# Attention and feed-forward on Trainium2: projection work mixed in from step 5 instead of step 8, and one PSUM tile for the feed-forward product

### What is the reference?

```python
def attn(x):
    keys    = x @ triu(Wk).T
    queries = x @ tril(Wq).T
    values  = x @ Wv.T                      # 16 heads of 64
    dot = einsum('bqhs,bkhs->bhqk', queries, keys) / 8
    out = einsum('bhqk,bkhs->bqhs', softmax(dot), values)
    return out @ Wu.T + bu
def ffn(x):
    pooled = x.reshape(..., 1024 // 64, 64).sum(axis=-2)
    return x @ weight.T + pooled @ disha
x = x + layernorm(attn(layernorm(x)))
x = x + layernorm(ffn(layernorm(x)))
```

### What does the change do?

`FILL_START`, the first step of a unit in which fillers are issued, goes from 8 to 5; how many thunks are issued in a step is the number left divided by the steps left, rounded up. In `ph34` of the second sequence, the feed-forward product of the odd row tiles goes to `psS1`, as that of all others does, and no longer to `psM`.

```diff
-        FILL_START = 8
+        FILL_START = 5
...
-        def psF(tc):
-            if bn == NB and tc % 2 == 1:
-                return psM, "psM"
-            return psS[1], "psS1"
-
         def s6(tc):
             j = tc % 2
-            pf, pfk = psF(tc)
             transpose_to_lnxt(lnb[j], f"lnb{j}", tc, f"p3b{b}t{tc}")
             for half in range(2):
                 for dc in range(NDC):
-                    p.op("pe", lambda e, half=half, dc=dc, pf=pf: e.matmul(
-                        pf[:, half * 512:(half + 1) * 512],
+                    p.op("pe", lambda e, half=half, dc=dc: e.matmul(
+                        psS[1][:, half * 512:(half + 1) * 512],
...
         def s78a(tc):
-            pf, pfk = psF(tc)
...
-            p.op("act", lambda e, pf=pf: e.activation(
-                fti[:], pf[:, :], AF.Identity, accum_out=fam3["sx"][j][:]),
-                reads=[pfk], writes=[fky, fk(fam3, "sx", j)],
+            p.op("act", lambda e: e.activation(
+                fti[:], psS[1][:, :], AF.Identity, accum_out=fam3["sx"][j][:]),
+                reads=["psS1"], writes=[fky, fk(fam3, "sx", j)],
...
-            p.op("act", lambda e, pf=pf: e.activation(
-                pf[:, :], pf[:, :], AF.Square, accum_out=fam3["sq"][j][:]),
-                reads=[pfk], writes=[pfk, fk(fam3, "sq", j)],
+            p.op("act", lambda e: e.activation(
+                psS[1][:, :], psS[1][:, :], AF.Square, accum_out=fam3["sq"][j][:]),
+                reads=["psS1"], writes=["psS1", fk(fam3, "sq", j)],
```

More of the change, by code:

```diff
@@ L742, in s6 @@
                         reads=[("lnxt", tc)] + [("slotB", half * 4 + k) for k in range(4)],
-                        writes=[pfk],
+                        writes=["psS1"],
                         tag=f"p4b{b}t{tc}f{half}_{dc}")
```

### What did one profiled run look like?

One profiled execution on the slowest core, in us unless ns is written; L12 is line 12 of the kernel. 1 busy time (PEld: TensorE's weight loads), 2 busy tenths in 40 slices (PEclk: granted clock), 3 DMA queues, 4 the chain that ended last, 5 costly groups with the idle time before them and its releaser, 6 DMA issues.

```text
span 2365.6 us, 28860 instructions; the slowest of 8 cores (2347.8 to 2365.6 us)
## 1 busy us (share of the span) xinstructions
PE 1675.4 (71%) x8793; PEld 619.7 (26%) x8793; DVE 664.6 (28%) x1515; ACT 1497.0 (63%) x1821; POOL 166.3 (7%) x324
## 2 busy tenths in 40 slices
PE   1358888888888654677764688888888875567773
PEld 1232332322222221123332232232322322113231
DVE  3441111122222323134554211111111113123544
ACT  3337877777777553556662577777787773555554
POOL 0000000000101000000000000000010000000000
PEclk9969999999998776788876798899999986879887
DMA  3330000001111112124553200000000002112443
GB/s 116 125 99 12 12 18 12 18 25 40 43 31 44 56 51 83 38 102 171 169 193 105 61 13 17 13 18 16 14 18 12 17 15 80 42 56 89 157 160 143
DMA packets 51592, 148.06 MB, mean 63 GB/s; under 512 B 14193, under 2 KB 15857, under 8 KB 51442
## 3 DMA queue, kind: packets, MB, share of 16 engines
q1 hardware_dynamic: 31986, 91.41, 12.3%
q0 software_dynamic: 19456, 54.81, 6.5%
HBM read 108.17 MB, written 33.82 MB: 60 GB/s over the span
## 4 chain that ended last, share of the span: by engine, by line
PE 47%; ACT 21%; issue 13%; DVE 11%; DMA 5%; ACTq 1%; DVEq 0%; SPq 0%; POOLq 0%; POOL 0%
ACT pt L509 11%; PE psS L499 10%; PE psM L520 5%; PE psO L520 5%; PE psM L423 4%; PE psO L525 4%; PE psM L525 4%; PE psM L454 3%; PE psO L423 2%; PE psO L454 2%; ACT fbuf L537 2%; PE psS L659 2%; PE psS L737 2%; PE psO L262 2%; DVE wc L249 2%
## 5 line engine op out<-in xcount | busy, mean ns | idle before, releaser
L509 ACT ACTIVATE pt<-psS 128x1024 bf16<-128x1024 f32 x1024 | 1027.3, 1023 | 493.6 <-PE psS L504 408.3
L504 PE MATMUL psS<-qf,kf 64*128 64x512 bf16 x1024 | 425.1, 415 | 0.0
L499 PE MATMUL psS<-qf,kf 64*128 64x512 bf16 x1024 | 424.9, 415 | 0.0
L520 PE MATMUL psO<-pt,vp 128*65 128x512 bf16 x512 | 210.7, 411 | 108.4 <-ACT pt L509 99.9
L520 PE MATMUL psM<-pt,vp 128*65 128x512 bf16 x512 | 211.1, 412 | 105.8 <-ACT pt L509 99.7
L262 PE MATMUL psO<-idn_s,wc 128*128 128x128 bf16 x464 | 60.9, 305 | 248.5 <-DVE wc L249 153.0
L499 PEld LDWEIGHTS psS<-qf,kf 64*128 64x128 bf16 x1024 | 95.5, 93 | 470.9 <-issue 470.8
L525 PE MATMUL psM<-pt,vp 128*65 128x512 bf16 x512 | 210.7, 412 | 0.0
L525 PE MATMUL psO<-pt,vp 128*65 128x512 bf16 x512 | 210.4, 411 | 0.0
L737 PE MATMUL psS<-slotB,lnxt 128*128 128x512 bf16 x384 | 121.9, 488 | 57.1 <-ACT lnxt L367 55.8
L659 PE MATMUL psS<-slotA,aofm 128*128 128x512 bf16 x512 | 128.2, 396 | 16.7 <-ACT psS L682 11.5
(11 more groups left out here) (117 smaller groups left out, 1912.2 us busy)
## 6 DMA issues: line engine op xcount, KB each, us to landing
xt<-x SPq DMA_DIRECT2D x64, 512.0 KB, 4.6
rbsb<-rrd POOLq DMA_DIRECT2D x128, 128.0 KB, 2.9
xp<-xt POOLq DMA_DIRECT2D x32, 512.0 KB, 3.4
xt<-xp SPq DMA_DIRECT2D x32, 512.0 KB, 3.4
out<-xt POOLq DMA_DIRECT2D x32, 512.0 KB, 2.9
wraw<-wu SPq DMA_DIRECT2D x16, 512.0 KB, 3.9
wraw<-wf SPq DMA_DIRECT2D x16, 512.0 KB, 4.1
fbuf<-x SPq DMA_DIRECT2D x16, 512.0 KB, 5.5
```

Of the source, the lines that this page charges most:

```text
L499: p.op("pe", lambda e: e.matmul(psS[sp][:, 0:512], kf[par][0:64, kc * 128:(kc + 1) * 128], qf[par][0:64, q0:q0 + 512], start=True, stop=Tr ...
L504: p.op("pe", lambda e: e.matmul(psS[sp][:, 512:1024], kf[par][64:128, kc * 128:(kc + 1) * 128], qf[par][64:128, q0:q0 + 512], start=True, ...
L509: p.op("act", lambda e: e.activation(pt[sp][:, :], psS[sp][:, :], AF.Exp, scale=SCALE), reads=[PSS[sp]], writes=[f"pt{sp}"], tag=f"u{uidx} ...
L520: p.op("pe", lambda e: e.matmul(psA[0:65, 0:512], vp[par][:, kc * 130:kc * 130 + 65], pt[sp][:, 0:512], start=(kc == 0), stop=(kc == KCN - 1),
```

### How long did it take before?

| what | value |
|---|---|
| median of 3 runs | 2371.0 us (2368.47 to 2432.8) |
| profiled execution, its time | 2367.15 us |
| its span on the slowest core | 2365.6 us |
| TensorE matmul busy | 1675.4 us (71%) |
| ScalarE busy | 1497.0 us (63%) |
| of that the exponentials, L509 | 1027.3 us, 1023 ns each |
| ScalarE idle before L509 | 493.6 us |
| VectorE busy | 664.6 us (28%) |
| mean granted TensorE clock, 8 cores | 0.859 to 0.883 |

### What was expected?

ScalarE's exponentials were taken to pace a unit's first eight steps, TensorE the last eight. Fillers' waits less spreading's gain, 0.65 us mean over 56 units, add 36 us to the 2371 us before: 2407 us, range 2378 to 2438.

### Faster or slower?

The kernel now needs 1.9% more time.

With the change the kernel takes 2413.82 us (median of 10 runs, 2411.13 to 2429.96) against 2371.26 us before (10 runs). The ratio is 1.0192, with a 95% interval of 1.0172 to 1.0212: slower by some 43 us. Medians and ranges here are over all executions; the ratios leave out those in which one die was disturbed.

The account below looks back on a forecast made before the run.

Parts of the forecast that it names:

- The size of the wait: At step 5 of an attention unit, a filler waits 1.63 us for the previous unit's tail to end its last multiply.
- The size of the gain: Spreading fillers over attention steps: TensorE's own work takes 0.85 us in a filler step, against 1.18 for one without.
- the forecast's sum: TensorE-bound attention unit, F its filler work: 17.65 + F us before, 18.29 + F after, 0.64 us longer.
- The forecast's remark that units with little filler work lose most: Attention units with little filler work lose nearly the whole 1.6 us.
- The second part: Feed-forward matmuls wait for the copy into lnxt (2.19 us), so a second PSUM tile lets nothing start earlier; no change.
- The way to the other side: Tail often ends before step 5, or evacuation waits shrink: 55 us off, 2316 us; faster by over 2% given 0.05.

### Why was the prediction right?

The forecast was 2407 us in a range of 2378 to 2438, slower, with the loss from fillers (the projections of the next head pair) that wait for the tail of the unit before; measured were 2413.82 us against 2371.26. The mechanism was right. That the size came so near is in part luck: the cost and the gain of one unit were both put too high.

**The main cause.** Moving the first step of the fillers from 8 to 5 puts them ahead of the moment at which the previous unit's tail lets go of its PSUM tile. TensorE runs in program order, so it stands still, and behind the filler the value matmul, the next scores and the next exponential wait too. With that line changed alone the kernel was slower by a ratio of 1.0227 (1.0179 to 1.0275), and TensorE waited for the tail's last multiply 46 times, 58.6 us in all, where it had waited once for 0.3 us (means of eight cores). With the tail's multiplies made independent of the transfers from DRAM (they multiply by ones, and the division by the row sums is left out), the same move of the fillers made the kernel faster, 2262.64 instead of 2293.49 us. The sign of the change hangs on the tail.

**The size of the wait.** The forecast read 1.63 us from one unit: multiply over 8.94 us after the unit's start, TensorE free 1.63 us earlier. A unit of the changed kernel shows 9.03 us and a wait of 1.86 us. On the mean of 45 waits it was 56.7 / 45 = 1.26 us. At the lower clock TensorE reaches step 5 later and the waits are shorter, as forecast; what the forecast did not see is how common that is. Of the 432 units on eight cores that have fillers and a tail before them, 101 had the full clock in their first 7 us and waited 2.06 us on average; 235 had a mean granted clock under 0.8 there and waited 0.65 us, 68 of them not at all; the 96 between waited 0.97 us. In a unit with a granted clock of 0.51 over 3.2 us of its steps 2 to 4, TensorE was free for step 5 at 8.24 us into the unit, the multiply was over at 8.99, and the filler waited 0.90 us.

**The size of the gain.** This is the term that was mis-sized. By the forecast's sum a unit takes 17.65 us beside its filler work before, and 7.31 + 11 x 0.85 = 16.66 us if the fillers start unhindered where TensorE reaches step 5, 7.31 us into the unit: a gain of 0.99 us. With the tail's wait taken away, it gave 25.7 us over 50 units (1 to 25 of both sequences), 0.51 each. The step that was wrong in it: it took every unit as bound by TensorE. Set side by side unit by unit, the two kernels without the tail's wait show where that holds (means of eight cores, one execution of each):

| units | number | gain each, tail's wait away | longer each by the change |
|---|---|---|---|
| query or key projection, 20 to 32 matmuls of 512 columns | 14 | 1.16 us | 0.23 us |
| query or key projection, 4 to 16 matmuls of 512 columns | 12 | 0.48 us | 0.52 us |
| value projection, 64 matmuls of 128 columns | 24 | 0.16 us | 1.46 us |

In the kernel before, the 14 units with much filler work take 25.6 us; they gain about what the sum gives. The 24 value units take 22.2 us, near the 21.0 us of the last unit of a sequence, which has no fillers, and gain almost nothing; they make 35 of the 44.6 us by which units 1 to 25 grew. The forecast's remark that units with little filler work lose most holds for them. The cost was overrated as well: 1.63 us, against 70.4 / 50 = 1.41 us in the account below, which holds more than the wait. So the net came out near: forecast 36 us, measured 43.

**The account.** Between the kernel as changed and the one with the tail's wait taken away, both with fillers from 5, units 1 to 25 differ by 1203.0 - 1132.6 = 70.4 us. The waits for the multiply are 54.2 us in these units, and the fillers' waits for VectorE's copies of their results are 15.8 us against 8.5, so 7.3 us more. Some 9 us are left. Less the 25.7 us that spreading gains, the 70.4 us are the 44.6 us by which those units grew.

A part of the 9 us is probably the clock. In units 1 to 25 the changed kernel spent 186.4 us at a granted clock of 0.5, against 156.2 us before and 159.6 us with the tail's wait taken away. Steps without fillers, at the full level (first two rows, two steps apart) and at the lower one (last two rows, one step apart):

```profile
560.61 0.38 PE L520 MATMUL psO<-pt,vp 128*65 128x512 bf16 x1 [2.32 <-ACT pt L509]
...
562.87 0.38 PE L520 MATMUL psO<-pt,vp 128*65 128x512 bf16 x1 [0.44 <-ACT pt L509]
...
585.92 0.38 PE L520 MATMUL psM<-pt,vp 128*65 128x512 bf16 x1 [2.32 <-ACT pt L509]
...
586.99 0.63 PE L520 MATMUL psM<-pt,vp 128*65 128x512 bf16 x1
...
588.52 0.64 PE L520 MATMUL psM<-pt,vp 128*65 128x512 bf16 x1
```

That is 1.13 us a step against 1.53. With 26.8 us more at the lower level, an estimate of the price is 26.8 x (1 - 1.13 / 1.53) = 7 us. No run isolated it.

**What the forecast left out.** In units 13 to 25 the first sequence lost 18.3 us and the second 12.4. In the first, VectorE also computes the row statistics of the next sequence, which stand in its queue right behind the tail. A filler that starts as soon as the tail ends finds its result stuck behind them. The timeline of the changed kernel:

```profile
591.61 1.20 DVE L573 TENSOR_REDUCE sxal<-xt 128x1 f32<-128x1024 f32 x1
...
591.83 0.81 PE L423 MATMUL psO<-lnxt,slotA 128*128 128x512 bf16 x3 [0.90 <-DVE stg L557]
...
592.73 1.21 DVE L576 SCALAR_TENSOR_TENSOR jnk<-xt 128x1024 f32<-128x1024 f32 x1
...
593.87 0.68 DVE L438 CAST kf<-psO 128x512 bf16<-128x512 f32 x1
...
594.70 0.59 PE L423 MATMUL psO<-lnxt,slotA 128*128 128x512 bf16 x2 [0.44 <-DVE kf L438]
```

The filler of 591.83 is copied at 593.87 only, when the statistics are through, and the next filler waits another 0.44 us. With fillers from step 8 the statistics are nearly over when the first filler starts:

```profile
580.69 0.82 PE L423 MATMUL psO<-lnxt,slotA 128*128 128x512 bf16 x3
...
580.98 0.07 DVE L576 DVE_READ_ACCUMULATOR jnk<-xt 128x1 f32 x1
...
581.62 0.69 DVE L438 CAST kf<-psO 128x512 bf16<-128x512 f32 x1 [0.57 <-PE psO L423]
```

The waits bear this out: in units 13 to 25 of the changed kernel, fillers wait for VectorE's copies 9.5 us in the first sequence and 1.9 us in the second (before: 5.5 and 4.7), while the waits for the multiply are 13.0 and 14.9 us. No run took the statistics away. Of the second sequence's 12.4 us, 5.0 come from one unit, in which GpSimd issued the transfer back from DRAM 5.1 us after the one to DRAM and not 2.2 us, so that the multiply ended 12.0 to 12.3 us after the tail's start. It did so on every core, in the kernel before too; why stays open.

**The second part.** The forecast was that one PSUM tile fewer for the feed-forward product changes nothing, because the matmuls wait for ScalarE's copy into lnxt, which comes after the square that frees the tile. With that part alone the kernel took 2370.63 us, ratio 1.0019 (0.9983 to 1.0054), and the stretch after the last tail 237.3 instead of 237.2 us. The feed-forward matmul still waits for the copy, 2.15 us.

**The way to the other side.** The forecast named, as the strongest way to be faster, that the tail often ends before step 5. Mostly it did not: 45 of the 54 units that have both fillers and a tail before them waited (mean of eight cores; the forecast counted 56). What the forecast priced at 55 us faster came out, with the wait gone, as 31 us.

### What carries over to other kernels?

Before work is put earlier into an in-order engine's queue, look up which buffer it writes and when the last reader of that buffer ends, and compare it with the moment at which the engine reaches the new place: here the reader, the tail's last multiply, ends 8.94 us into the unit, and TensorE is there at 7.31 us. Compare them in slow units too: in this kernel the wait was 2.06 us at the full clock and 0.65 us where the clock was low. Slack of an engine can be used only from the reader's end on, and one wait in the queue delays everything behind it, the other engine's critical work included. Slack is also worth something only where the engine sets the pace: here the same move gained 1.16 us in units full of filler work and 0.16 us in the value units. To learn what spreading is worth, take the wait away in a pair of kernels; the plain comparison shows only the difference of two terms.

### What was not expected?

Letting the tail's multiplies read a tile of ones, and not the reciprocals that come back from DRAM, made even the kernel with fillers from step 8 faster by 3.1% (ratio 0.9688, 0.9666 to 0.9710), though its fillers had waited for the tail only once, for 0.3 us. In the kernel before, VectorE's first multiply waited for the DRAM round trip 588.7 us in all on the slowest core, and in units 26 to 31 the preparation of the next weights stood behind it; without the wait those twelve units were 69 us shorter. Eight of the twelve host conversions, and in each of these eight TensorE waited 16.5 to 16.8 us for them before and 8.4 to 8.6 us without that wait (means of eight cores). The Trainium skill, page "Perfetto Trace Analysis", section "Tensor Engine Instruction (MATMUL, LD_WEIGHTS)", says that the execution queues of ScalarE and VectorE are strictly first in, first out; the trace agrees, since TensorE's waits for the conversions at L249 fell from 153.0 to 85.1 us.

The round trip in the kernel after, in a unit whose tail's first multiply starts at 565.09:

```profile
559.97 0.50 POOL L542 DMA_DIRECT2D rrd<-fbuf  x1 [16.37 <-ACT fbuf L539]
...
562.16 0.53 POOL L544 DMA_DIRECT2D rbsb<-rrd  x1 [1.69 <-DMA rrd<-fbuf]
562.67 0.52 POOL L548 DMA_DIRECT2D rbsb<-rrd  x1
```

From the first transfer's issue at 559.97 to the multiply at 565.09 pass 5.12 us, for 4 KB out and 256 KB back. The Trainium skill, page "DMA: Bandwidth & Descriptors", section "Anatomy of one DMA — SWDGE (gpsimd) path", puts the fixed cost of one such transfer at about 2 us, mostly the wait for the confirmation that the data has landed. The trace agrees in kind: the transfers of `rbsb` land 2.7 to 3.8 us after their issue, 2.9 in the median.

TensorE's clock, too, was uneven from unit to unit. Two stretches of the kernel after, by windows (start:end, length, busy time and count of each engine, granted clock, share of the DMA engines, GB/s):

```profile
586.40:589.60 3.20, 3.20 (x11) 0.67 (x10) 0.00 (x0) 2.15 (x3) 1.04 (x2) 0.51 0.20 54
...
560.60:570.00 9.40, 6.91 (x31) 2.12 (x32) 4.28 (x6) 5.87 (x7) 1.55 (x3) 1.00 0.17 40
```

Both follow on the 2.32 us for which TensorE waits at a unit's start. In the first the granted clock is 0.51, the level of 1.2 GHz, and a scores matmul is shown with 0.60 us; in the second it is 1.00, the level of 2.4 GHz, with 0.39 us. So that wait alone doesn't explain the drop. Nor does it take a longer stop: in units 1 to 25 of the kernel before, 2.32 us is TensorE's longest on every core, and the granted clock fell to 0.5 in them 304 times (400 units on eight cores). What explains the drops stays open.
